# A mixture-of-experts stage rewritten: experts as row tiles without a spread buffer, a gather that writes PSUM with a step of four, and result copies that add the bias

## The chip, the cores and the metric

The kernel runs on one core of one Trainium2 chip. The metric is the device time of one launch in microseconds (us), as the median of several runs; lower is better. PE is the matmul engine (TensorE), DVE the vector engine, ACT the scalar engine, POOL is GpSimd and SP the queue that issues the DMAs.

## The reference, cut to what matters

The input x has 16 sequences of 512 tokens and 256 channels, all in fp32. Four RWKV layers run first; the change does not touch them. Then follows a mixture of experts that is computed like this (32 experts `e` times 4 sets `s`, groups of `g` = 32 neighbouring tokens):

```python
grouped = x.reshape(b, s // g, g, d)                     # 256 groups of 32 tokens
logits = jnp.einsum('bntd,des->bntes', grouped, Wc) + bc + tie
perm = (logits == jnp.max(logits, axis=-3, keepdims=True))   # each (e, s) picks one token of each group
permuted = jnp.einsum('bntd,bntes->bnesd', grouped, perm)    # the gather
inner = relu(jnp.einsum('bnesd,esdf->bnesf', permuted, W1) + b1)     # 256 -> 32
result_permuted = jnp.einsum('bnesf,esdf->bnesd', inner, W2) + b2    # 32 -> 256
result = jnp.einsum('bnesd,bntes->bntd', result_permuted, perm)
```

The input of this part is the layer normalised x, and its result is added to x.

## The kernel before, in words

`rwkv_moe` calls `layers` (lines 57 to 672) and then `experts` (lines 675 to 1087). Every engine has its own stream of instructions, written out by hand and tied to the others by semaphores; nothing reorders the work of one engine. `experts` handles the 16 sequences in two chunks of eight (`Fori(0, CHUNKS)`), and a chunk has 128 groups of tokens (`NG`). A chunk goes through four stages, one after the other:

- **Gather** (PE lines 818 to 861, ACT 942 to 970, DVE 996 to 1043). For each sequence `s`, DVE adds, normalises (`norm`, lines 998 to 1015, with a power on POOL in its middle) and turns logits into the 0/1 matrix (`choose`, lines 1017 to 1027). PE transposes and computes logits. `gather(c, s, r)`, called for r = 0 and 1, multiplies 32 tokens by 128 choices on a row tile of the array (32 rows by 128 columns): 16 matmuls for a call, each in two passes in the trace, since they are fp32. Row tile `g` writes bank `4 + g` of PSUM. A call covers two of the four token tiles and both channel blocks. Then four copies of 128x512 (ACT line 966 for g = 0, 1, DVE line 1039 for g = 2, 3) bring the banks into `perm_x[channel, cb, es, n]`, n being the group. Group number n changes fastest in `perm_x`, and a bank holds it in another order, so each copy writes single floats, 512 bytes apart. DVE runs in the order norm(s+2), its copies of r = 0, choose(s+1), its copies of r = 1. PE's next `gather` waits for all four copies (`gat_act`, `gat_dve`).
- **W1** (PE line 890, DVE line 1049). Column tiles (128 rows by 32 columns) give `inner`, 32 rows for each of the four sets, with bias and ReLU on DVE. The weights stream through a ring of two buffers (`ring`, issued on SP at line 761).
- **W2** (PE line 907). To use the whole array, each expert's `inner` is spread into a block diagonal matrix `spread[128, 4 x 128]` in `work`: DVE clears `work` (line 1045, one MEMSET), and ACT (line 976) and DVE (line 1054) copy two sets each, 32x128 a copy. One expert then takes two matmuls of 128x512. Two experts are one step `q` (16 steps in a chunk), which fills four banks while the other four are emptied. ACT (line 987) and DVE (line 1064) empty two banks each into `res_t[channel, n, cb, es]`, again one float at a time, 1024 bytes apart. `res_t` takes the place of `perm_x`.
- **Back** (PE lines 915 to 935, DVE 1068 to 1085). For each of 32 token tiles `t`: eight transposes out of `res_t` (`back(t)`, line 920), two DVE additions of the bias `b2` into `res` (line 1080, 128x512 each), four matmuls with the 0/1 matrix (line 932, column tiles), and a DVE addition to x (line 1073). `back(t + 1)` is issued ahead of the matmuls of `t`.

## Time and profile before

| | |
|---|---|
| median of 3 runs | 3467.31 us (3467.19 to 3469.79) |
| profiled execution, device time | 3464.62 us |
| its span, first to last instruction | 3462.7 us, mean granted TensorE clock 0.968 |
| busy over the span | PE 3212.3 us (93%), PE weight loads 2397.9 us, DVE 3000.0 us, ACT 1649.5 us |
| `experts` in the trace | about 2960 us to 3462.7 us |

In the views below, times are microseconds from the start of the span, a duration marked "mean ns" is that of one instruction, and L907 is line 907 of the kernel. In a timeline row the first number is the start, the second the time that the row covers, and the bracket holds the idle time before it on that engine and what ended it. Two instructions of one engine can overlap by some 0.1 us, so two starts in a row, not a duration, give the pace.

### The profile page before, as it was taken

What the parts mean: (1) busy time and instruction counts of PE and PEld (TensorE: products, weight loads), DVE (VectorE), ACT (ScalarE), POOL (GpSimd) and SP (SyncE); (2) the same over time, 40 slices, a digit from 0 to 9 for tenths busy, and PEclk for the clock granted to TensorE, in tenths of its full rate; (3) what the DMA queues carried; (4) which work ended last, traced back from release to release, by engine and by line L of the source; (5) the groups of instructions that cost most, each with busy time, mean ns of one, the idle gap of its engine ahead of it and who ended that gap; (6) DMA issues with size and microseconds to landing.
All of it is one profiled execution on the core that took longest, in us unless ns stands there. A gap on an engine that the chain in (4) does not pass through costs nothing. (4 is left out here: it accounts for less than half of the span.)

```text
span 3462.7 us, 44285 instructions
## 1 busy us (share of the span) xinstructions
PE 3212.3 (93%) x15360; PEld 2397.9 (69%) x15360; DVE 3000.0 (87%) x5381; ACT 1649.5 (48%) x1846; POOL 175.6 (5%) x119
## 2 busy tenths in 40 slices
PE   2899999999999999999999999999999999579579
PEld 1677677777777777777777777777777777355355
DVE  7999999998988888888888888898888884578768
ACT  1444453455555555555555555555555554243352
POOL 1001100100000000000000000000000000000000
PEclk8999999999999999999999999999999999789789
DMA  2000000001100000011000000110000000424423
GB/s 74 13 12 24 24 24 17 19 25 52 37 24 24 24 24 24 24 52 36 24 24 24 24 24 24 51 37 24 24 24 24 24 13 12 143 99 135 130 79 109
DMA packets 116097, 141.23 MB, mean 41 GB/s; under 512 B 4400, under 2 KB 111280, under 8 KB 112944
## 3 DMA queue, kind: packets, MB, share of 16 engines
q1 hardware_dynamic: 116016, 140.14, 12.3%
q8 instruction: 51, 0.84, 0.1%
q14 instruction: 30, 0.25, 0.0%
HBM read 89.80 MB, written 50.33 MB: 40 GB/s over the span
## 5 line engine op out<-in xcount | busy, mean ns | idle before, releaser
L283 PE MATMUL pair<-wcv_w,kf 128*128 128x256 f32 x4096 | 905.1, 379 | 3.7 <-ACT kf L382 3.7
L283 PEld LDWEIGHTS pair<-wcv_w,kf 128*128 128x128 f32 x4096 | 773.2, 190 | 133.4 <-issue 34.1
L275 PE MATMUL pair<-xk_hi,wck_w_hi 128*128 128x512 f32 x1024 | 411.6, 402 | 5.3 <-DVE xk_lo L598 5.3
L275 PE MATMUL pair<-xk_hi,wck_w_lo 128*128 128x512 f32 x1024 | 399.5, 390 | 0.0
L275 PE MATMUL pair<-xk_lo,wck_w_hi 128*128 128x512 f32 x1024 | 399.4, 390 | 0.0
L283 PE MATMUL pair<-wo_w,rw 128*128 128x256 f32 x1024 | 261.8, 414 | 63.6 <-DVE rw L641 63.6
L371 ACT ACTIVATE h<-pair,par 128x512 f32<-128x512 f32 x256 | 185.6, 777 | 264.7 <-PE pair L293 259.3
L415 ACT ACTIVATE th<-pair 128x1024 f32<-128x1024 f32 x64 | 65.7, 1026 | 500.3 <-PE pair L266 500.3
L398 ACT ACTIVATE v_sb<-pair 128x1024 f32<-128x1024 f32 x64 | 65.6, 1025 | 473.2 <-PE pair L266 473.2
L283 PEld LDWEIGHTS pair<-wo_w,rw 128*128 128x128 f32 x1024 | 213.4, 210 | 105.5 <-issue 70.0
L382 ACT ACTIVATE kf<-kf 128x1024 f32<-128x1024 f32 x256 | 271.5, 1060 | 8.1
L380 ACT ACTIVATE kf<-pair 128x1024 f32<-128x1024 f32 x256 | 258.1, 1008 | 3.9 <-PE pair L275 3.9
L524 DVE TENSOR_TENSOR xd<-h 128x1024 f32<-128x1024 f32 x128 | 156.5, 1223 | 97.3 <-ACT h L371 97.3
L266 PE MATMUL pair<-k_x,kvr_w 128*128 128x512 f32 x512 | 232.2, 597 | 4.4 <-DVE k_x L529 4.4
L283 PE MATMUL pair<-wcr_w,xd 128*128 128x256 f32 x1024 | 231.7, 379 | 2.3 <-issue 2.3
L266 PE MATMUL pair<-r_x,kvr_w 128*128 128x512 f32 x512 | 230.4, 593 | 0.3 <-DVE y L568 0.2
L266 PE MATMUL pair<-v_x,kvr_w 128*128 128x512 f32 x512 | 230.2, 592 | 0.0
L275 PEld LDWEIGHTS pair<-xk_hi,wck_w_hi 128*128 128x128 f32 x1024 | 192.9, 188 | 45.2 <-issue 5.7
L448 POOL TENSOR_TENSOR rstd<-ve,eps_pow 128x8 f32<-128x8 f32 x65 | 106.4, 1637 | 2272.3 <-DVE ve L476 2272.3
L275 PEld LDWEIGHTS pair<-xk_hi,wck_w_lo 128*128 128x128 f32 x1024 | 192.6, 188 | 40.4
L275 PEld LDWEIGHTS pair<-xk_lo,wck_w_hi 128*128 128x128 f32 x1024 | 192.9, 188 | 39.7
L283 PEld LDWEIGHTS pair<-wcr_w,xd 128*128 128x128 f32 x1024 | 189.7, 190 | 26.1 <-issue 2.9
(106 smaller groups left out, 5115.5 us busy)
## 6 DMA issues: line engine op xcount, KB each, us to landing
x_mem<-x SPq DMA_DIRECT2D x64, 512.0 KB, 2.9
x<-x_mem SPq DMA_DIRECT2D x48, 512.0 KB, 3.9
xa<-x_mem SPq DMA_DIRECT2D x32, 512.0 KB, 3.9
ring<-w_in SPq DMA_DIRECT2D x16, 1024.0 KB, 4.8
x<-x_in SPq DMA_DIRECT2D x16, 512.0 KB, 3.9
inner<-x_in SPq DMA_DIRECT2D x16, 512.0 KB, 5.6
x_mem<-xa SPq DMA_DIRECT2D x16, 512.0 KB, 6.4
out<-xa SPq DMA_DIRECT2D x16, 512.0 KB, 3.0
```

Of the source, the lines that this page charges most:

```text
L266: last = pe.matmul(pair[:, m, :], w[:, cb, m * P:(m + 1) * P], inp[:, cb, :], start=cb == 0, stop=cb == CB - 1)
L275: last = pe.matmul(pair[:, j, :], w[a][:, cb, m * P:(m + 1) * P], inp[b][:, cb, :], start=cb == 0 and a + b == 0, stop=cb == CB - 1 and (a ...
L283: last = pe.matmul(pair[:, t // 2, (t % 2) * C:(t % 2 + 1) * C], inp[:, b, t * P:(t + 1) * P], w[:, b, :], start=b == 0, stop=b == nb - 1)
L371: last = act.activation(h[a][:, cb, 1:], pair[:, cb, :], ACT.Identity, bias=col(bi, n, cb), scale=col(wi, n, cb))
L380: act.activation(wide, flat(pairs[(j + 3) % 4]), ACT.Relu).then_inc(relu_done, 1)
L382: act.activation(wide, wide, ACT.Square).then_inc(squared, 1)
L398: act.activation(v_sb[:], pairs[1][:], ACT.Identity).then_inc(v_copied, 1)
L415: act.activation(th[:], pairs[0][:], ACT.Tanh, scale=0.5).then_inc(th_ready, 1)
L448: pool.tensor_tensor(rstd[:], ve[:], eps_pow[:], ALU.pow).then_inc(rs, 1)
L524: dve.tensor_tensor(xd[a][:], h[a][:, :, 1:], h[a][:, :, 0:T], ALU.subtract).then_inc(ds_[a], 1)
```

## The change

The gather. A call for `r` now covers one channel block and all four token tiles, and the matmul of token tile `t` writes every fourth column of its bank from column `t`. A bank then holds (es, t) with t fastest. The group number is n = 32 g + 4 s + t in place of 4 (4 s + t) + g, so that a copy reads its bank straight through and writes runs of four floats. ACT makes three of the four copies, DVE one.

W2. `spread`, its clearing, its 256 small copies (lines 976 and 1054, both chunks) and their semaphores go. Each set is a row tile of 32 rows that writes its own bank: eight matmuls of 32x128 for an expert in place of two of 128x512. Each bank is emptied in pieces of 128x128, eight by ACT and eight by DVE for a step q, in place of two pieces of 128x512 for each; every piece adds its `b2`, now laid out by channel.

Back. The transposes read group 32 g + t. The two DVE additions of the bias become two plain copies, one on ACT and one on DVE, with a semaphore of its own each.

```diff
@@ -679,7 +679,6 @@
 
 
     ROWS = E_ * NG // (TT * C)
-    SPREAD = 2 * TT * C // (S_ * NG)
     ctx = ExitStack()
     with ctx:
         def sb(name, shape):
...
@@ -692,7 +691,7 @@
-        b2 = sb("b2", [P, C])
+        b2 = sb("b2", [P, CB, ES])
...
@@ -701,7 +700,6 @@
-        spread = work[:].rearrange("p (b s n) -> p b s n", b=SPREAD, s=S_)
...
@@ -723,9 +721,9 @@
-        zeroed, spread_act, spread_dve = sem("zeroed"), sem("spread_act"), sem("spread_dve")
-        rtd, rc, od, fin = sem("rtd"), sem("rc"), sem("od"), sem("fin")
+        rtd, od, fin = sem("rtd"), sem("od"), sem("fin")
+        rc_act, rc_dve = sem("rc_act"), sem("rc_dve")
...
@@ -851,13 +849,10 @@
                 if k:
                     pe.wait_ge(gat_act, 2 * CH * c + k)
                     pe.wait_ge(gat_dve, 2 * CH * c + k)
-                for t in range(2):
+                for t in range(TT):
                     for g in range(GT):
-                        for cb in range(CB):
-                            last = pe.matmul(banks[4 + g][:, (t * CB + cb) * ES:(t * CB + cb + 1) * ES],
-                                             xi[G * g:G * g + G, s % ROWS, 2 * r + t, cb * P:(cb + 1) * P],
-                                             pT[G * g:G * g + G, s % 2, 2 * r + t, :], start=True, stop=True,
-                                             tile_position=(G * g, 0))
+                        last = pe.matmul(banks[4 + g][:, t::TT], xi[G * g:G * g + G, s % ROWS, t, r * P:(r + 1) * P],
+                                         pT[G * g:G * g + G, s % 2, t, :], start=True, stop=True, tile_position=(G * g, 0))
                 last.then_inc(gat, 1)
 
             with pe.Fori(0, CHUNKS) as c:
...
@@ -896,17 +891,20 @@
                 for q in range(C1):
                     if q % (OCT // 2) == 0:
                         pe.wait_ge(w_loaded, 16 * (2 * NOCT * c + NOCT + q // (OCT // 2)) + 16)
-                    if q >= 2:
+                    if q < 2:
+                        pe.wait_ge(inn, E_ * c + E_ - 8 * (1 - q))
+                    else:
                         pe.wait_ge(res_act, C1 * c + q - 1)
                         pe.wait_ge(res_dve, C1 * c + q - 1)
                     for j in range(2):
                         e = 2 * q + j
-                        pe.wait_ge(spread_act, E_ * c + e + 1)
-                        pe.wait_ge(spread_dve, E_ * c + e + 1)
+                        pe.wait_ge(inn, E_ * c + e + 1)
                         for cb in range(CB):
-                            last = pe.matmul(banks[4 * (q % 2) + CB * j + cb][:],
-                                             w2[:, (e // OCT) % 2, e % OCT, cb * P:(cb + 1) * P],
-                                             spread[:, e % SPREAD].rearrange("p s n -> p (s n)"), start=True, stop=True)
+                            for s in range(S_):
+                                last = pe.matmul(banks[4 * (q % 2) + s][:, (CB * j + cb) * NG:(CB * j + cb + 1) * NG],
+                                                 w2[EF * s:EF * s + EF, (e // OCT) % 2, e % OCT, cb * P:(cb + 1) * P],
+                                                 inner[EF * s:EF * s + EF, e, :], start=True, stop=True,
+                                                 tile_position=(EF * s, 0))
                     last.then_inc(w2d, 1)
 
                 pe.wait_ge(res_act, C1 * (c + 1))
...
@@ -914,18 +912,20 @@
 
                 def back(t):
                     if t >= 2:
-                        pe.wait_ge(rc, 2 * (TD * c + t - 1))
+                        pe.wait_ge(rc_act, TD * c + t - 1)
+                        pe.wait_ge(rc_dve, TD * c + t - 1)
                     for g in range(GT):
                         for cb in range(CB):
                             last = pe.transpose(banks[2 * (t % 2) + g // 2][:, ((g % 2) * CB + cb) * P:((g % 2) * CB + cb + 1) * P],
-                                                res_t[:, GT * t + g, cb, :], ident[:])
+                                                res_t[:, TD * g + t, cb, :], ident[:])
                     last.then_inc(rtd, 1)
 
                 back(0)
                 for t in range(TD):
                     if t + 1 < TD:
                         back(t + 1)
-                    pe.wait_ge(rc, 2 * (TD * c + t) + 2)
+                    pe.wait_ge(rc_act, TD * c + t + 1)
+                    pe.wait_ge(rc_dve, TD * c + t + 1)
                     if t >= 2:
                         pe.wait_ge(fin, TD * c + t - 1)
                     for g in range(GT):
...
@@ -961,32 +961,30 @@
                         channels(s + 1)
                     for r in range(2):
                         act.wait_ge(gat, 2 * (CH * c + s) + r + 1)
-                        for g in range(2):
-                            n0 = GT * (TT * s + 2 * r) + g
-                            last = act.activation(perm_x[:, :, :, n0:n0 + GT + 1:GT].rearrange("p cb es t -> p t cb es"),
-                                                  banks[4 + g][:].rearrange("p (t cb es) -> p t cb es", t=2, cb=CB), ACT.Identity)
+                        for g in range(GT - 1):
+                            n0 = TD * g + TT * s
+                            last = act.activation(perm_x[:, r, :, n0:n0 + TT],
+                                                  banks[4 + g][:].rearrange("p (es t) -> p es t", t=TT), ACT.Identity)
                         last.then_inc(gat_act, 1)
                     if s + 1 < CH:
                         perm_rows(s + 1)
-                act.wait_ge(zeroed, c + 1)
-
-                def spread_low(e):
-                    act.wait_ge(inn, E_ * c + e + 1)
-                    for s in range(S_ // 2):
-                        last = act.activation(spread[EF * s:EF * s + EF, e % SPREAD, s, :], inner[EF * s:EF * s + EF, e, :],
-                                              ACT.Identity)
-                    last.then_inc(spread_act, 1)
-
-                for e in range(SPREAD):
-                    spread_low(e)
+
                 for q in range(C1):
                     act.wait_ge(w2d, C1 * c + q + 1)
-                    for e in range(2 * q + SPREAD, min(2 * q + SPREAD + 2, E_)):
-                        spread_low(e)
-                    for cb in range(CB):
-                        last = act.activation(res_t[:, :, cb, 2 * q * S_:(2 * q + 1) * S_].rearrange("p n s -> p s n"),
-                                              banks[4 * (q % 2) + cb][:].rearrange("p (s n) -> p s n", s=S_), ACT.Identity)
+                    for s in range(S_ // 2):
+                        for j in range(2):
+                            es = (2 * q + j) * S_ + s
+                            for cb in range(CB):
+                                last = act.activation(res_t[:, :, cb, es], banks[4 * (q % 2) + s][:, (CB * j + cb) * NG:(CB * j + cb + 1) * NG],
+                                                      ACT.Identity, bias=b2[:, cb, es:es + 1])
                     last.then_inc(res_act, 1)
+
+                for t in range(TD):
+                    act.wait_ge(rtd, TD * c + t + 1)
+                    if t >= 2:
+                        act.wait_ge(od, TD * c + t - 1)
+                    act.activation(res[:, t % 2, 0:2, :], banks[2 * (t % 2)][:].rearrange("p (g c) -> p g c", g=2),
+                                   ACT.Identity).then_inc(rc_act, 1)
 
         @block.vector
         def _(dve):
...
@@ -1034,35 +1032,27 @@
                         norm(s + 2)
                     for r in range(2):
                         dve.wait_ge(gat, 2 * (CH * c + s) + r + 1)
-                        for g in range(2, GT):
-                            n0 = GT * (TT * s + 2 * r) + g
-                            last = dve.tensor_copy(perm_x[:, :, :, n0:n0 + GT + 1:GT].rearrange("p cb es t -> p t cb es"),
-                                                   banks[4 + g][:].rearrange("p (t cb es) -> p t cb es", t=2, cb=CB))
+                        for g in range(GT - 1, GT):
+                            n0 = TD * g + TT * s
+                            last = dve.tensor_copy(perm_x[:, r, :, n0:n0 + TT],
+                                                   banks[4 + g][:].rearrange("p (es t) -> p es t", t=TT))
                         last.then_inc(gat_dve, 1)
                         if r == 0 and s + 1 < CH:
                             choose(s + 1)
 
-                dve.memset(work[:], 0.0).then_inc(zeroed, 1)
                 for e in range(E_):
                     if e % 4 == 0:
                         dve.wait_ge(w1d, B1 * c + e // 4 + 1)
                     dve.tensor_scalar(inner[:, e, :], banks[4 + (e // 4) % 4][:, (e % 4) * NG:(e % 4 + 1) * NG],
                                       b1[:, e:e + 1], 0.0, ALU.add, ALU.max).then_inc(inn, 1)
-                def spread_high(e):
-                    dve.wait_ge(inn, E_ * c + e + 1)
-                    for s in range(S_ // 2, S_):
-                        last = dve.tensor_copy(spread[EF * s:EF * s + EF, e % SPREAD, s, :], inner[EF * s:EF * s + EF, e, :])
-                    last.then_inc(spread_dve, 1)
-
-                for e in range(SPREAD):
-                    spread_high(e)
                 for q in range(C1):
                     dve.wait_ge(w2d, C1 * c + q + 1)
-                    for e in range(2 * q + SPREAD, min(2 * q + SPREAD + 2, E_)):
-                        spread_high(e)
-                    for cb in range(CB):
-                        last = dve.tensor_copy(res_t[:, :, cb, (2 * q + 1) * S_:(2 * q + 2) * S_].rearrange("p n s -> p s n"),
-                                               banks[4 * (q % 2) + CB + cb][:].rearrange("p (s n) -> p s n", s=S_))
+                    for s in range(S_ // 2, S_):
+                        for j in range(2):
+                            es = (2 * q + j) * S_ + s
+                            for cb in range(CB):
+                                last = dve.tensor_scalar(res_t[:, :, cb, es], banks[4 * (q % 2) + s][:, (CB * j + cb) * NG:(CB * j + cb + 1) * NG],
+                                                         b2[:, cb, es:es + 1], None, ALU.add)
                     last.then_inc(res_dve, 1)
 
                 def add(t):
...
@@ -1076,10 +1066,8 @@
                     dve.wait_ge(rtd, TD * c + t + 1)
                     if t >= 2:
                         dve.wait_ge(od, TD * c + t - 1)
-                    for a in range(2):
-                        dve.tensor_tensor(res[:, t % 2, 2 * a:2 * a + 2, :],
-                                          banks[2 * (t % 2) + a][:].rearrange("p (g c) -> p g c", g=2),
-                                          b2[:].unsqueeze(1).to_broadcast([P, 2, C]), ALU.add).then_inc(rc, 1)
+                    dve.tensor_copy(res[:, t % 2, 2:4, :], banks[2 * (t % 2) + 1][:].rearrange("p (g c) -> p g c", g=2))\
+                       .then_inc(rc_dve, 1)
                     if t:
                         add(t - 1)
                 add(TD - 1)
...
@@ -1123,7 +1111,7 @@
-        "b2_in": a["L0_ffn_b2"].reshape(ES, C),
+        "b2_in": a["L0_ffn_b2"].reshape(ES, CB, P).transpose(2, 1, 0),
```

## Rows read from the trace of the kernel before

**Rows 1.** Busy time by stretch: gather, W1, W2, back of the first chunk.
```profile
core 0: us, PE busy (x) PEld busy (x) DVE busy (x) ACT busy (x) POOL busy (x), PEclk, DMA share, GB/s
2966.20:3074.40 108.20, 61.40 (x642) 44.33 (x642) 83.92 (x184) 46.17 (x56) 8.06 (x8) 0.78 0.39 127
3074.40:3094.90 20.50, 16.15 (x512) 15.09 (x513) 11.33 (x36) 2.48 (x8) 0.00 (x0) 0.93 0.45 157
3094.90:3155.05 60.15, 56.84 (x128) 23.27 (x128) 44.02 (x94) 48.06 (x88) 0.00 (x0) 1.00 0.28 91
3155.05:3209.10 54.05, 52.55 (x512) 33.51 (x512) 51.21 (x97) 0.00 (x0) 0.00 (x0) 0.97 0.55 183
```

**Rows 2.** Timeline of DVE: norm of sequences 2 and 7 in both chunks.
```profile
2986.51 1.22 DVE L1000 TENSOR_TENSOR xa<-xa,inner 128x1024 f32<-128x1024 f32 x1
3044.88 1.22 DVE L1000 TENSOR_TENSOR xa<-xa,inner 128x1024 f32<-128x1024 f32 x1
...
3233.98 1.23 DVE L1000 TENSOR_TENSOR xa<-xa,inner 128x1024 f32<-128x1024 f32 x1
3293.61 1.25 DVE L1000 TENSOR_TENSOR xa<-xa,inner 128x1024 f32<-128x1024 f32 x1
```

**Rows 3.** Timeline of DVE: copies and choose around one norm.
```profile
3043.12 1.93 DVE L1039 COPY big<-bank 128x512 f32<-128x512 f32 x2
...
3050.58 1.86 DVE L1039 COPY big<-bank 128x512 f32<-128x512 f32 x2
3052.29 0.73 DVE L1021 SCALAR_TENSOR_TENSOR perm<-bank,bct 128x512 f32<-128x512 f32 x1
...
3054.38 2.49 DVE L1039 COPY big<-bank 128x512 f32<-128x512 f32 x2
```

**Rows 4.** Groups by line and form; busy us, mean ns of one.
```profile
L1080 DVE TENSOR_TENSOR work<-bank,b 128x512 f32<-128x512 f32 x128 | 82.4, 686 | 3.9 <-PE bank L920 3.9
...
L1039 DVE COPY big<-bank 128x512 f32<-128x512 f32 x64 | 67.6, 1143 | 15.4 <-PE bank L857 15.4
L987 ACT ACTIVATE big<-bank 128x512 f32<-128x512 f32 x64 | 61.4, 1059 | 4.7 <-PE bank L907 4.0
L1064 DVE COPY big<-bank 128x512 f32<-128x512 f32 x64 | 60.9, 1027 | 5.6 <-PE bank L907 4.8
...
L1049 DVE TENSOR_SCALAR inner<-bank,b 128x128 f32<-128x128 f32 x64 | 18.0, 345 | 19.5 <-PE bank L890 19.5
L948 ACT ACTIVATE work<-bank 128x512 f32<-128x512 f32 x32 | 17.4, 601 | 116.8 <-PE bank L825 116.8
```

**Rows 5.** The page's costliest groups: ACT with two pointers, ACT on 1024 elements.
```profile
L371 ACT ACTIVATE h<-pair,par 128x512 f32<-128x512 f32 x256 | 185.6, 777 | 264.7 <-PE pair L293 259.3
L415 ACT ACTIVATE th<-pair 128x1024 f32<-128x1024 f32 x64 | 65.7, 1026 | 500.3 <-PE pair L266 500.3
```

**Rows 6.** Timeline of PE: two fp32r passes of the layers, two gather calls.
```profile
2889.97 0.39 PE L275 MATMUL pair<-xk_lo,wck_w_hi 128*128 128x512 f32 x1
...
2890.20 0.40 PE L275 MATMUL pair<-xk_hi,wck_w_lo 128*128 128x512 f32 x1
...
3041.33 1.29 PE L857 MATMUL bank<-work,inner 32*128 32x128 f32 x32 [3.67 <-DVE big L1039]
...
3069.39 2.27 PE L857 MATMUL bank<-work,inner 32*128 32x128 f32 x32 [2.63 <-ACT big L966]
```

**Rows 7.** Timeline: end of W1 on DVE, start of back on PE.
```profile
3093.15 1.13 DVE L1049 TENSOR_SCALAR inner<-bank,b 128x128 f32<-128x128 f32 x4 [0.62 <-PE bank L890]
...
3155.08 3.10 PE L920 MATMUL bank<-ident,big 128*128 128x128 f32 x16 [2.05 <-ACT big L987]
```

**Rows 8.** Timeline: one token tile of back on PE, where DVE was early.
```profile
3159.12 0.86 PEld L920 LDWEIGHTS bank<-ident,big 128*128 128x128 f32 x8 [0.81 <-DVE work L1080]
...
3160.15 0.16 PEld L932 LDWEIGHTS bank<-work,perm 128*32 128x32 f32 x8 [0.17 <-issue]
...
3160.72 0.86 PEld L920 LDWEIGHTS bank<-ident,big 128*128 128x128 f32 x8 [0.41 <-issue]
```

## The prediction

> **What bounds the kernel now.** I first read the busy times by stretch, to find the stages and the engine that is full in each; then, for every stage, the timeline of that engine, to see whether it has gaps; then the groups by line, for the duration of one instruction. The change touches only the last 500 us. In a chunk the gather takes 108.2 us, W1 20.5, W2 60.2 and back 54.1 [rows 1]. In the gather DVE is busy 83.9 of 108.2 us and PE 61.4; from one norm to the next DVE has no gap but the wait for POOL's power inside norm, so DVE's order of work is the bound. Five norms apart are 58.37 us in the first chunk and 59.63 in the second, 11.80 us a sequence [rows 2]. A sequence is one norm (3044.88 to 3050.58, 5.70), a pair of copies (to 3052.29, 1.71), choose (to 3054.38, 2.09) and a second pair (3043.12 to 3044.88, 1.76; up to 2.3 where ACT starts its pair in the same instant) [rows 2, 3]. In W2 PE is busy 56.8 of 60.2 us [rows 1]: PE is the bound. In back PE (52.6 of 54.1) and DVE (51.2) are both full [rows 1], so it must be asked which comes free.
>
> **W2.** It runs from the end of the last `inner` (3093.15 + 1.13 = 3094.28) to the first transpose of back (3155.08): 60.8 us [rows 7]. PE's 128 records there are 56.84 us, 3.55 us for each of the 16 steps [rows 1]. All that goes. The new matmuls have exactly the form of a gather call: 32 records on four row tiles that write four banks. Such a call took 1.29 us at 2.4 GHz, and 2.27 at the lower clock [rows 6]. So PE no longer bounds; the copies out of PSUM do.
> - ACT, eight pieces of 128x128 a step. 512 contiguous elements take 601 ns [rows 4] and 1024 take 1026 [rows 5], so an element is 0.83 ns and 128 of them 282 ns. Single floats written far apart cost (1059 - 601)/512 = 0.89 ns more each [rows 4], 115 ns for 128. A pointer operand (the bias) costs (777 - 601)/2 = 88 ns [rows 4, 5]. That is 485 ns. In the row with pointers a pair takes 2 x 185.6/256 = 1.45 us [rows 5], so a start follows 0.67 us after the last, 0.10 less than the duration. The pace is then 0.38 us, and a step is 3.05 us. Without any overlap it would be 8 x 0.485 = 3.9.
> - DVE, eight of the same size. The 128x128 form with a pointer takes 345 ns [rows 4], and four of them 1.13 us [rows 7], a pace of 0.26. Scattered writes add (1027 - 686)/512 x 128 = 85 ns [rows 4], so 0.35 us each and 2.8 us a step, below ACT.
> - The spread copies and their waits go; the MEMSET lay beside W1's first matmuls and gives nothing. Each piece waits for `w2d`, but PE fills the other four banks meanwhile and needs 1.3 to 2.3 of 3.05 us, so no copy should find its bank unready.
>
> W2 becomes 0.2 + 16 x 3.05 + 0.2 = 49.2 us, 11.6 less. W1 itself has the same matmuls, the same DVE work and the same loads of weights on SP: zero.
>
> **Gather.** DVE drops from four copies a sequence to two. What one costs depends on whether a run of four floats is priced like a contiguous write or like single floats: no row has such runs. The ends are 686 ns for a contiguous 128x512 (the two-input form) and 1027 for a scattered one [rows 4]. I take the contiguous end: single floats cost about the same 512 bytes apart (1.86/2 = 0.93 us a copy [rows 3]) and 1024 bytes apart (60.9/64 = 0.95 [rows 4]), and about as much on ACT (61.4/64 = 0.96) as on DVE, which looks like a price for each place in memory visited and not for each element. The pace is 0.65 us. A sequence on DVE is then 5.70 + 2.09 + 2 x 0.65 = 9.1. What is late next: PE must do two gather calls, transposes and logits in that time. After the r = 0 copy the second call runs 0.15 + 1.3 us and lies under choose (2.09); ACT's three copies (2 x 0.48 + 0.60 = 1.6 us by the contiguous price [rows 4]) and the first call of the next sequence lie under norm. I allow 0.15 us for the waits that show: 9.25, 2.55 less than 11.80, and 12.7 us for five sequences. Behind the last norm stand 29.5 us (3044.88 to 3074.40 [rows 1, 2]) in which copies and calls alternate with no norm. Of its six pairs, the first loses 1.06, the last two 2.44 - 1.56 = 0.88 each, the other three about 0.8 each (choose and logits take over): 5.2 us. The gather saves 17.9 us a chunk.
>
> The price on PE: a matmul now writes every fourth column. No row shows one. A pass in fp32 of 512 columns takes 0.44 us (56.84/128 [rows 1]), a pass in fp32r starts 0.23 us after the last [rows 6], so an fp32 pass writes PSUM at about half the rate that the port has shown. I take the step as free; the other ends are double time for a call (2.6 us) and, worst, double time with no overlap among the row tiles. The Trainium skill speaks against me, in Advanced Engine Details and Errata, section Memory Cachelines: PSUM works in lines of 8 bytes, and any access that is not contiguous slows matmuls "significantly"; for SBUF the same section gives 16 byte lines with full speed from two hits on a line, which is the case of the new copies. No run here shows either yet, and the first one is a rival below.
>
> **Back.** DVE gives one of two 686 ns operations to ACT and has slack. But PE needs its own 1.60 us a tile: where DVE had been ready (released by "issue"), the transposes started at 3159.12, the matmuls at 3160.15 and the next transposes at 3160.72 [rows 8]. That is the stage's pace ((3209.1 - 3155.1)/32 = 1.69 with its ends [rows 1]). PE issues the same instructions afterwards, so I count zero. In W2 PE will be less busy and may enter back at 1.2 GHz; it does so now as well (16 transposes in 3.10 us [rows 7]).
>
> **Sum.** 2 x (17.9 + 11.6) = 59 us. Of the profiled execution, 3464.6 - 59.0 = 3405.6 us; that execution lies 2.7 us below the median of the runs, so the forecast is 3408.3 us. Its own uncertainty (ACT's pace 0.34 to 0.41, DVE's copy 0.55 to 0.75) is about 3394 to 3422.
>
> **The rivals.**
> 1. Runs of four cost as much as single floats. DVE's copies are then 0.86 each, ACT's three 2.8 us and in sight: a sequence takes 9.9, the tail loses 1 us. Gather saves 5 x 1.9 + 1 = 10.5 a chunk: 3423. For it: nothing shows the contrary. 12%.
> 2. ACT's small pieces do not overlap (0.485 us each). W2 is 0.4 + 16 x 3.88 = 62.5, 1.7 us longer than now, so the total is 3467.3 - 2 x (17.9 - 1.7) = 3435. For it: the overlap is taken from pieces four times as long, and nothing shows it for 128 elements on ACT. 15%.
> 3. The step in PSUM doubles a call to 2.6 us. DVE's second copy waits 0.7 us in each sequence and the tail's four calls lose 1.3 each: 5 x 0.8 + 5.2 = 9 us a chunk, 3426. This is the mild form of the skill's rule. 12%.
> 4. Slower than before: the step both doubles a pass and undoes the overlap of row tiles. An fp32 pass of 128 columns alone is 0.44/4 = 0.11 us, so a call is 32 x 0.22 = 7 us. PE then bounds the gather: a sequence takes two calls and about 4.1 us of transposes and logits (61.40/8 = 7.7 us of PE a sequence [rows 1], less two calls of 1.3 to 2.3), 18.1 us, and the tail 29.5 - 5.2 + 4 x 5.7 = 47, against 88.5 us now for the same part: +49, less 11.6 in W2, twice: 3542. It decides the sign from a call of about 4.4 us (5 x (2 x 4.4 + 4.1) + 24.3 + 4 x 3.1 = 101 us = 88.5 + 11.6, rounded). 7%.
> 5. Two or three of 1 to 3 at once: 3440 to 3475. 6%, a third of it on each side of no change and within it.
> 6. Back does get faster, or ACT's pace is nearer 0.3: down to 3380. 3%.
> The forecast itself has 45%.
>
> **How the numbers follow.** The likeliest case gives 3408. The range takes in rivals 1 to 3 and the near part of 6: 3385 to 3445. Faster (by over 0.2%, about what a measurement of this kernel can tell from no change): 45 + 12 + 15 + 12 + 3 + 2 = 89%. Within 0.2%: 2%, rounded up to 3. Slower: 7 + 2, less the rounding, 8%.
>
> **What would show it.** DVE's norms 9.2 to 9.3 us apart confirm the gather; the 128x512 copies near 0.6 (ACT) and 0.7 us (DVE) confirm the runs of four, near 1.05 rival 1. A gather call of 32 records in 1.29 us at the full clock says the step is free; 2.6 or 7 us says rival 3 or 4. Steps q 3.05 us apart with ACT without gaps confirm W2; 3.9 is rival 2, and gaps on ACT in W2 would mean that PE was late after all. Back should keep 1.60 us a tile. If W2's PE were slower than a gather call, or the transposes of back changed their pace, the prediction would be wrong in a place that I have counted as settled.

## The result: 0.9761 of the time before

The changed kernel takes 3385.11 us (median of 4 runs, 3383.22 to 3387.58) against 3467.86 for the kernel before: a ratio of 0.9761 with a 95% interval of 0.9744 to 0.9778, some 83 us less. The forecast was 3408 us, 59 us less, and the time lies on the low end of the range (3385); as a ratio it is a hair below it, 0.9761 against 3385/3467.3 = 0.9763. The profiled execution of the changed kernel is the longest of its four (3387.58 us, span 3385.4), that of the kernel before (3464.62) lies below all four of its own; between the two spans lie 77.3 us, and the sum is taken apart on these.

The four stages, in us, read from the timelines of both traces. Gather runs from the first addition in norm to the first matmul of W1, W1 from there to the end of the last `inner`, W2 from there to the first transpose of back, back from there to the next chunk or the end of the span:

| | gather | W1 | W2 | back |
|---|---|---|---|---|
| before, first chunk | 108.2 | 19.9 | 60.8 | 58.3 |
| after, first chunk | 91.2 | 19.9 | 39.8 | 59.9 |
| before, second chunk | 110.5 | 21.4 | 60.9 | 56.6 |
| after, second chunk | 92.3 | 19.7 | 39.6 | 57.6 |
| saved, both | 35.2 | 1.7 | 42.3 | -2.6 |
| forecast | 35.8 | 0 | 23.2 | 0 |

The stages sum to 76.6 us; 0.7 more lie ahead of `experts`. So the gather came as worked out, and W2 gave 19 us more. The 1.7 us of W1 are nothing that the change did: in the experiments with the same W1 it takes 19.6 to 21.7 us (24.0 in one), with waits for the weights of varying length. The lines of the changed kernel that answer to the rows of before follow. First the timeline of DVE with the norms of sequences 2 and 7 in each chunk, as [rows 2]:

```profile
2985.84 1.22 DVE L998 TENSOR_TENSOR xa<-xa,inner 128x1024 f32<-128x1024 f32 x1
3031.80 1.21 DVE L998 TENSOR_TENSOR xa<-xa,inner 128x1024 f32<-128x1024 f32 x1
...
3196.79 1.22 DVE L998 TENSOR_TENSOR xa<-xa,inner 128x1024 f32<-128x1024 f32 x1
3242.88 1.22 DVE L998 TENSOR_TENSOR xa<-xa,inner 128x1024 f32<-128x1024 f32 x1
```

Five norms apart are now 45.96 and 46.09 us, 9.2 a sequence (11.80 before; 9.25 forecast). They give 12.4 and 13.5 us (12.7 forecast), the part behind the last norm 4.7 in each chunk (5.2 forecast). The groups by line, as [rows 4], show why: the copies of the gather (lines 966 and 1037) cost what a contiguous copy costs (598 ns against 601 in [rows 4], 686 against 692 in line 1069 below), and W2's pieces (978 and 1054) are new.

```profile
L978 ACT ACTIVATE big<-bank,b 128x128 f32<-128x128 f32 x256 | 76.1, 551 | 42.9 <-PE bank L904 42.2
L1054 DVE TENSOR_SCALAR big<-bank,b 128x128 f32<-128x128 f32 x256 | 75.7, 495 | 3.4 <-PE bank L904 2.3
...
L966 ACT ACTIVATE big<-bank 128x512 f32<-128x512 f32 x96 | 50.4, 598 | 56.2 <-PE bank L854 55.9
L1069 DVE COPY work<-bank 128x512 f32<-128x512 f32 x64 | 44.3, 692 | 39.6 <-PE bank L919 39.6
L854 PE MATMUL bank<-work,inner 32*128 32x128 f32 x1024 | 44.0, 315 | 24.6 <-DVE big L1037 18.7 <-ACT big L966 3.4 <-ACT work L955 2.2
...
L1037 DVE COPY big<-bank 128x512 f32<-128x512 f32 x32 | 21.9, 686 | 17.6 <-PE bank L854 17.6
```

A piece of W2 lasts 551 ns on ACT and 495 on DVE, longer than the 485 and 430 that I had worked out. But 256 of them on ACT fill only 76.1 us, 0.297 us each: they overlap by almost half, and not by the 0.1 us that I had given as the overlap of two instructions. The timeline of W2's start shows the pace and the clock:

```profile
3075.42 1.13 DVE L1046 TENSOR_SCALAR inner<-bank,b 128x128 f32<-128x128 f32 x4 [0.62 <-PE bank L885]
3076.50 2.07 PE L904 MATMUL bank<-inner,ring 32*128 32x128 f32 x64 [1.15 <-DVE inner L1046]
3077.74 12.56 ACT L978 ACTIVATE big<-bank,b 128x128 f32<-128x128 f32 x42 [21.21 <-PE bank L904]
...
3082.74 1.17 PE L904 MATMUL bank<-inner,ring 32*128 32x128 f32 x32 [1.05 <-ACT big L978]
...
3085.03 1.17 PE L904 MATMUL bank<-inner,ring 32*128 32x128 f32 x32 [1.12 <-ACT big L978]
...
3087.32 2.09 PE L904 MATMUL bank<-inner,ring 32*128 32x128 f32 x32 [1.12 <-ACT big L978]
...
3089.60 2.09 PE L904 MATMUL bank<-inner,ring 32*128 32x128 f32 x32 [0.19 <-ACT big L978]
3092.22 2.09 PE L904 MATMUL bank<-inner,ring 32*128 32x128 f32 x32 [0.52 <-ACT big L978]
3094.51 2.09 PE L904 MATMUL bank<-inner,ring 32*128 32x128 f32 x32 [0.20 <-ACT big L978]
```

While a call takes 1.17 us the steps are 2.29 us apart, which is 8 pieces at 0.285 us. At 3087 the clock has fallen to 1.2 GHz (granted 0.50 from there to 3100), a call takes 2.09 us, and every second step is 2.62 us. Back starts at the lower clock too, and then keeps its pace, as in [rows 8], although DVE now waits:

```profile
3116.31 3.65 PE L919 MATMUL bank<-ident,big 128*128 128x128 f32 x16 [3.27 <-ACT big L978]
...
3121.92 0.16 PEld L932 LDWEIGHTS bank<-work,perm 128*32 128x32 f32 x8 [0.17 <-issue]
...
3122.49 0.86 PEld L919 LDWEIGHTS bank<-ident,big 128*128 128x128 f32 x8 [0.41 <-issue]
...
3123.51 0.16 PEld L932 LDWEIGHTS bank<-work,perm 128*32 128x32 f32 x8 [0.17 <-issue]
3123.62 0.60 ACT L986 ACTIVATE work<-bank 128x512 f32<-128x512 f32 x1 [1.00 <-PE bank L919]
3123.62 0.69 DVE L1069 COPY work<-bank 128x512 f32<-128x512 f32 x1 [0.57 <-PE bank L919]
3124.08 0.86 PEld L919 LDWEIGHTS bank<-ident,big 128*128 128x128 f32 x8 [0.41 <-issue]
```

The first 16 transposes of back in the second chunk, in the kernel before and in the changed one:

```profile
3406.14 1.94 PE L920 MATMUL bank<-ident,big 128*128 128x128 f32 x16 [2.05 <-ACT big L987]
...
3327.85 3.65 PE L919 MATMUL bank<-ident,big 128*128 128x128 f32 x16 [3.24 <-ACT big L978]
```

### The profile page after: what moved, and what is told of

Read it like the earlier page. It is cut to its first block and busy times, and to the rows that moved or that the text cites. A ratio compares the mean times of both kernels' runs of the same rounds, so it can differ in the third digit from the quotient of the medians.

```text
span 3385.4 us, 45883 instructions
## 1 busy us (share of the span) xinstructions
PE 3142.1 (93%) x16128; PEld 2387.8 (71%) x16128; DVE 2903.9 (86%) x5347; ACT 1645.5 (49%) x2006; POOL 175.4 (5%) x119
## 5 line engine op out<-in xcount | busy, mean ns | idle before, releaser
L415 ACT ACTIVATE th<-pair 128x1024 f32<-128x1024 f32 x64 | 65.5, 1024 | 501.0 <-PE pair L266 501.0
L275 PEld LDWEIGHTS pair<-xk_lo,wck_w_hi 128*128 128x128 f32 x1024 | 192.8, 188 | 39.6
```

The costliest lines, as they stand in the source:

```text
L275: last = pe.matmul(pair[:, j, :], w[a][:, cb, m * P:(m + 1) * P], inp[b][:, cb, :], start=cb == 0 and a + b == 0, stop=cb == CB - 1 and (a ...
L415: act.activation(th[:], pairs[0][:], ACT.Tanh, scale=0.5).then_inc(th_ready, 1)
```

## The experiments

### One part alone

In the first the new gather is put into the kernel before, in the second the old gather into the changed one (the edits here and below are shortened to what matters):

```diff
 first: the kernel before with
+                        last = pe.matmul(banks[4 + g][:, t::TT], xi[G * g:G * g + G, s % ROWS, t, r * P:(r + 1) * P],
+    ACT: perm_x[:, r, :, n0:n0 + TT] for g = 0, 1, 2;  DVE: the same for g = 3;  n0 = TD * g + TT * s
-                                                res_t[:, GT * t + g, cb, :], ident[:])
+                                                res_t[:, TD * g + t, cb, :], ident[:])
 second: the changed kernel with these lines the other way round
```

> The kernel before with the new gather alone (its copies, and the new number of a group; spread, W2 and the biased back stay old). Theory (the stages follow one another, so their savings add, and the trace of the changed kernel has 17.0 and 18.2 us less in its two gathers): 35 us off 3467, so 3432, W2 and back unchanged at 60.8 and 58.3. Rival (part of the gather's gain came from what W2 or back leave behind, the clock above all): under 28 us, 3440 or more.

> The changed kernel with the old gather (old copies and old number of a group), so W2 and back alone are new. Theory (savings add): W2 21 us less in each chunk, back 1 to 1.6 us more, about 40 us off, 3427. Rival (what my prediction had): 23 us off, 3444; or the two parts help each other, and this one alone gives under 33 us.

Measured: the gather alone 3430.26 us, a ratio of 0.9899 (0.9883 to 0.9916); W2 and back alone 3424.82, 0.9886 (0.9869 to 0.9902); the kernel before, beside them, 3464.63. The stages moved as in the changed kernel: gather 91.2 and 92.9 us with W2 at 60.7 and 60.8 in the first, W2 40.0 and 39.8 with the gather at 109.9 and 108.7 in the second. The product of the ratios is 0.9786, the changed kernel's 0.9761; the difference of 0.0025 lies within what the three intervals (0.0017 to each side) leave open together. So the savings add, and 23 us for W2 was too low by itself.

### What the gather's copies and its step in PSUM cost

Both edits let a gather matmul write 128 columns side by side. Then the copies either read with a step and write the same runs of four, or read straight through and write single floats:

```diff
-                        last = pe.matmul(banks[4 + g][:, t::TT], xi[...]
+                        last = pe.matmul(banks[4 + g][:, t * ES:(t + 1) * ES], xi[...]
 read with a step (ACT and DVE):
-    perm_x[:, r, :, n0:n0 + TT], banks[4 + g][:].rearrange("p (es t) -> p es t", t=TT)
+    perm_x[:, r, :, n0:n0 + TT], banks[4 + g][:].rearrange("p (t es) -> p es t", t=TT)
 write singles (ACT and DVE):
+    perm_x[:, r, :, n0:n0 + TT].rearrange("p es t -> p t es"), banks[4 + g][:].rearrange("p (t es) -> p t es", t=TT)
```

> The changed kernel, but each gather matmul writes 128 columns side by side, and the copies read PSUM with a step of 128 floats to write the same runs of four. Theory (PSUM has room for a step on either side): no change against the changed kernel, 3385, a call of 32 records in 1.17 us, copies 0.60 and 0.69 us. Rival A (a step in PSUM costs the reader): copies at 0.9 to 1.1 us, 3395 to 3405. Rival B (the step costs the matmul, hidden in 1.17 us): the call gets shorter than 1.17 us, by up to half, and the whole up to 4 us faster.

> The changed kernel, but each gather matmul writes 128 columns side by side and the copies read the bank straight through, so that they write single floats 512 bytes apart, as in the kernel before. Three copies stay on ACT and one on DVE. Theory (a run of four is priced as a contiguous write, a single is not): copies 1.0 to 1.1 us in place of 0.60 and 0.69, norms 9.9 in place of 9.0 to 9.3 us apart, each gather 7 to 11 us longer, 3400 to 3407. Rival (what counts is that DVE makes one copy in place of two): norms within 0.3 us of the changed kernel's, under 6 us in all.

Measured: 3388.11 us, 0.9776 (0.9759 to 0.9792), for the read with a step, and 3405.03, 0.9825 (0.9809 to 0.9842), for single floats. The groups by line, read with a step first:

```profile
L966 ACT ACTIVATE big<-bank 128x512 f32<-128x512 f32 x96 | 50.4, 597 | 56.2 <-PE bank L854 55.9
L854 PE MATMUL bank<-work,inner 32*128 32x128 f32 x1024 | 43.9, 315 | 24.6 <-DVE big L1037 18.7 <-ACT big L966 3.4 <-ACT work L955 2.2
...
L1037 DVE COPY big<-bank 128x512 f32<-128x512 f32 x32 | 21.9, 685 | 17.6 <-PE bank L854 17.6
```

Single floats:

```profile
L966 ACT ACTIVATE big<-bank 128x512 f32<-128x512 f32 x96 | 92.5, 1101 | 42.5 <-PE bank L854 42.5
L854 PE MATMUL bank<-work,inner 32*128 32x128 f32 x1024 | 43.0, 310 | 44.4 <-ACT work L955 21.8 <-DVE big L1037 14.6 <-ACT big L966 8.0
...
L1037 DVE COPY big<-bank 128x512 f32<-128x512 f32 x32 | 35.6, 1113 | 22.2 <-PE bank L854 22.2
```

A step of four columns in PSUM costs nothing on either side: PE is busy 44.0 us with it and 43.9 without, the copies last 598 and 686 ns or 597 and 685. The order of writes in SBUF costs 500 ns on ACT and 430 on DVE for 512 elements; the two gathers take 100.5 and 99.9 us in place of 91.2 and 92.3. That is 16.9 of the 35.2 us saved, so about half of the gather's gain is the runs of four. The rest came with the other differences that stay in this kernel: DVE makes two copies a sequence and not four, and a call takes 1.17 us and not 1.29. The experiment with ACT's copies below bears out the first, the second was not tested by itself. The kernel could have had the runs of four with the reads stepped and no step in the matmul.

### What sets the pace of W2's pieces

Two looks, each at one execution. The first leaves out ACT's bias, so half of the results lack it; the second lets each piece write its 128 results side by side, which gives them in another order:

```diff
 first:
-                                                      ACT.Identity, bias=b2[:, cb, es:es + 1])
+                                                      ACT.Identity)
 second:
-    ACT and DVE: res_t[:, :, cb, es]
+    ACT and DVE: perm_x[:, cb, es, :]
```

> The changed kernel with ACT's pieces in W2 without the bias operand (the bias of sets 0 and 1 is left out); DVE's pieces keep it. Its clearest reading is the pace of ACT in W2. Theory (the pointer's 88 ns lie under the piece before, so they never were in the pace, and this is one of the two places where my 0.38 us went wrong): pieces shorter by some 0.09 us each, but the step q stays at 2.28 us where PE is early, W2 39.5 to 40. Rival (the pointer is in the pace and ACT alone bounds): W2 shorter by up to 16 x 8 x 0.09 = 11 us, or by as much as DVE then allows.

> The changed kernel, but every piece of W2 writes its 128 results side by side in the same memory (so the order of the results is another, and what back reads is permuted). The same number of pieces, elements and pointers. Theory (a piece's pace is 128 x 1.7 ns of scattered writes and 0.07 us more): the pace falls from 0.285 to 0.18 us or a little over, the step from 2.28 to about 1.5 us, until PE's call (1.2 us at 2.4 GHz, 2.1 at 1.2 GHz) bounds; W2 27 to 36 us. Rival (a fixed time per instruction sets the pace): the step stays within 0.2 us of 2.28.

Measured: 3386.63 us and W2 39.2 and 39.3 us without the bias (39.8 and 39.6 with it), 3381.59 us and W2 35.5 and 36.0 with contiguous pieces. Groups and timeline of PE, without the bias first:

```profile
L1054 DVE TENSOR_SCALAR big<-bank,b 128x128 f32<-128x128 f32 x256 | 74.4, 473 | 3.9 <-PE bank L904 3.2
L978 ACT ACTIVATE big<-bank 128x128 f32<-128x128 f32 x256 | 74.0, 552 | 46.1 <-PE bank L904 45.8
```
```profile
3081.35 1.24 PE L904 MATMUL bank<-inner,ring 32*128 32x128 f32 x32 [1.85 <-DVE big L1054]
3083.59 4.32 PE L904 MATMUL bank<-inner,ring 32*128 32x128 f32 x64 [1.01 <-DVE big L1054]
```

Contiguous pieces:

```profile
L978 ACT ACTIVATE big<-bank,b 128x128 f32<-128x128 f32 x256 | 67.3, 465 | 45.5 <-PE bank L904 45.4
L1054 DVE TENSOR_SCALAR big<-bank,b 128x128 f32<-128x128 f32 x256 | 67.1, 342 | 4.1 <-PE bank L904 4.0
```
```profile
3092.91 1.17 PE L904 MATMUL bank<-inner,ring 32*128 32x128 f32 x32 [1.10 <-ACT big L978]
3094.98 1.17 PE L904 MATMUL bank<-inner,ring 32*128 32x128 f32 x32 [0.90 <-ACT big L978]
```

The pointer is not in the duration (552 ns without it, 551 with it); I had expected the duration to fall by 90. In the pace it can hardly be seen: the steps at full clock are 2.24 to 2.29 us in place of 2.29, under 0.01 us a piece of the 0.088 in my sum. But PE is now released by DVE and no longer by ACT, which has eight short waits within W2 where it had none; so DVE bounds here, and ACT's own pace without the pointer is not measured. And contiguous writes shorten a piece by 86 ns on ACT and 153 on DVE, but the step only from 2.29 to 2.07 us, a pace of 0.26. My theory for the second look (scattered writes make up most of the pace) fell: it is the rival, a nearly fixed time for each instruction of this size, that holds, with 0.03 us on top for scattered writes.

Two more looks, again at one execution each, tell whose pace that is. They move one of the four banks from DVE to ACT, or from ACT to DVE:

```diff
-                    for s in range(S_ // 2):            (ACT)
-                    for s in range(S_ // 2, S_):        (DVE)
+                    for s in range(3):                  or range(1)
+                    for s in range(3, S_):              or range(1, S_)
```

> The changed kernel, but ACT empties three of the four banks of a step in W2 (12 pieces of 128x128) and DVE one (4 pieces). It tells which engine set the step of 2.28 us. Theory A (ACT's own pace is 0.285 us, the two engines are level by chance): a step of 12 x 0.285 = 3.4 us, W2 56 to 58 us, 3420. Theory B (ACT's own pace is 0.07 + 128 x 0.83 or x 1.7 ns, 0.18 to 0.29, and DVE set the step): 2.2 to 2.5 us at the fast end, W2 37 to 41. My prediction's 0.38 would be 4.6 us a step.

> The changed kernel, but DVE empties three of the four banks of a step in W2 (12 pieces) and ACT one (4 pieces). Theory A (DVE's own pace is about 0.285 us too): 3.4 us a step, W2 56 to 58, 3420. Theory B (ACT set the step): 12 pieces at a DVE pace of 0.2 are 2.4 us, W2 about 40. My prediction's 0.35 would be 4.2 us a step, W2 69.

Measured: 3405.63 us and W2 51.1 and 51.3 us where ACT has twelve, 3408.89 us and W2 51.2 and 51.6 where DVE has. From the timeline of the first:

```profile
3090.81 2.09 PE L904 MATMUL bank<-inner,ring 32*128 32x128 f32 x32 [0.94 <-ACT big L978]
3092.97 1.29 DVE L1054 TENSOR_SCALAR big<-bank,b 128x128 f32<-128x128 f32 x4 [1.71 <-PE bank L904]
3093.91 2.09 PE L904 MATMUL bank<-inner,ring 32*128 32x128 f32 x32 [1.00 <-ACT big L978]
3096.06 1.32 DVE L1054 TENSOR_SCALAR big<-bank,b 128x128 f32<-128x128 f32 x4 [1.80 <-PE bank L904]
3097.01 2.09 PE L904 MATMUL bank<-inner,ring 32*128 32x128 f32 x32 [1.01 <-ACT big L978]
```

And of the second:

```profile
3093.00 2.09 PE L904 MATMUL bank<-inner,ring 32*128 32x128 f32 x32 [1.02 <-DVE big L1054]
3095.15 1.25 ACT L978 ACTIVATE big<-bank,b 128x128 f32<-128x128 f32 x4 [1.86 <-PE bank L904]
3096.10 2.09 PE L904 MATMUL bank<-inner,ring 32*128 32x128 f32 x32 [1.02 <-DVE big L1054]
```

Both steps are 3.10 us for twelve pieces: 0.26 us a piece on ACT and 0.26 on DVE. Neither theory named that number (0.285, or one engine much faster). The engines are level, each near 0.26. In the 3.10 us the other engine is busy for only 1.3. A piece of DVE lasts 0.46 us in the first of the two, so four of them follow each other by (1.32 - 0.46)/3 = 0.29 us; if the busy engine's pace is the same for that time, its remaining eight pieces take (3.10 - 4 x 0.29)/8 = 0.24. That the two slow each other by some 0.04 us a piece when both write scattered floats is worked out so, not measured by itself.

### A fuller PE in W2

```diff
+                        for s in range(S_):
+                            last = pe.matmul(banks[4 * (q % 2) + s][:, CB * j * NG:(CB * j + 1) * NG],   # cb = 0 once more
+                                             w2[EF * s:EF * s + EF, (e // OCT) % 2, e % OCT, 0:P], ...
```

> The changed kernel with four matmuls more for each expert in W2, which write the values of the first four once more (12 for 8), so PE has half as much again to do. Theory (in W2 the granted clock falls to 1.2 GHz because PE is idle half the time, a call then takes 2.1 us, every second step loses 0.3 us, and back starts at the lower clock; fuller, PE keeps 2.4 GHz, where 1.5 calls take 1.75 of 2.28 us): steps of 2.28 throughout, W2 2 us shorter and back 1 to 1.5 us shorter in each chunk, 6 us in all, 3379. Rival (the clock falls all the same): 1.5 calls take 3.1 us at the lower clock, and W2 is 10 us longer, 3405.

Measured: 3381.62 us (3378.06 to 3389.1), a ratio of 0.9755 (0.9739 to 0.9772), not to be told from the changed kernel. The trace shows the mechanism and its small worth. Busy times of the same stretch, changed kernel, then with the filler:

```profile
3080.00:3115.00 35.00, 25.41 (x448) 21.88 (x448) 34.49 (x118) 34.66 (x118) 0.00 (x0) 0.65 0.41 133
```
```profile
3080.00:3115.00 35.00, 24.91 (x759) 22.32 (x756) 33.68 (x119) 33.68 (x119) 0.00 (x0) 1.00 0.45 150
```

The granted clock (the third number from the end) is 0.65 without the filler and 1.00 with it, and the steps are 2.29 us throughout. W2 is 1.0 and 0.7 us shorter, back 0.4 and 0.6, less than the 2 and 1 to 1.5 expected: the first call is longer too, and the clock falls in back's first transposes (granted 0.50 from 3120 to 3122; 16 of them still take 3.42 us).

### Two versions that are faster

The first edit empties two banks with one instruction in W2, in runs of two floats, and puts the bias back into back as DVE's two additions. The second lets ACT make all four copies of the gather for the first six sequences of a chunk:

```diff
 first:
+        twos = [ctx.enter_context(nc.psum_tensor(f"two{a}", [P, 2, 512], F32)) for a in range(4)]
+                            last = act.activation(res_t[:, :, cb, es:es + 2],
+                                                  twos[2 * (q % 2)][:, :, (CB * j + cb) * NG:(CB * j + cb + 1) * NG].rearrange("p s n -> p n s"),
+                                                  ACT.Identity)                 (DVE: es + 2 and the other two banks)
 second:
-                        for g in range(GT - 1):                                 (ACT)
+                        for g in range(GT if s + 2 < CH else GT - 1):           (ACT; DVE copies in the last two sequences alone)
```

> The changed kernel, but in W2 one instruction empties two sets at once: it reads two banks and writes runs of two floats, 4 pieces of 256 for each engine and step in place of 8 of 128; the bias moves back to DVE's two additions in back, as in the kernel before. Theory (a run of two already pays most of the price of a place only once; back is bound by PE's 1.60 us a tile, so DVE's second addition costs nothing): ACT needs 4 x 0.3 = 1.2 us a step, so PE bounds at 1.3 (2.4 GHz) to 2.3 us (1.2 GHz); W2 22 to 36 us in place of 39.7, back the same, 3350 to 3378. Rival A (two engines that write the same 16 bytes get in each other's way, or stepping over PSUM banks is slow): 0.45 us a piece or more, no gain. Rival B (back was bound by DVE after all and the changed kernel hid it): back 2 us or more longer in a chunk.

> The changed kernel, but for the first six sequences of a chunk ACT makes all four copies of a call, and DVE makes none (the last two sequences keep three and one). Theory (in the gather DVE's order of work is the bound, and a DVE copy is 0.6 us of it): norms 7.8 to 7.9 us apart in place of 9.0, five of them in a chunk, so 5 to 7 us off each gather, 3372 to 3376 in all. Rival (PE's chain of two calls, transposes and logits comes next and shows at once): norms 8.5 us or more apart, under 5 us in all.

> Both edits together: ACT makes all copies of the first six sequences, W2 is emptied in runs of two floats from two banks at once, and back adds the bias on DVE. Theory (different stages, so the gains add): the 3354 us of the second edit less the 10 to 13 of the first, 3341 to 3345. Rival: the first edit is worth nothing, 3354.

Measured: runs of two 3354.11 us, 0.9678 (0.9662 to 0.9694); ACT's copies 3371.76, 0.9724 (0.9708 to 0.9740); both 3339.84, 0.9637 (0.9621 to 0.9653). In the first W2 takes 24.8 us in both chunks. Its groups and PE's timeline, with the first transposes of back as the last row:

```profile
L1061 DVE TENSOR_TENSOR work<-two,b 128x512 f32<-128x512 f32 x128 | 82.3, 686 | 3.0 <-PE two L919 3.0
...
L1045 DVE COPY big<-two 128x256 f32<-128x256 f32 x128 | 44.2, 427 | 5.1 <-PE two L905 4.1
L976 ACT ACTIVATE big<-two 128x256 f32<-128x256 f32 x128 | 41.8, 464 | 49.9 <-PE two L905 49.6
```
```profile
3096.12 1.17 PE L905 MATMUL two<-inner,ring 32*128 32x128 f32 x32 [0.62 <-DVE big L1045]
3097.46 1.17 PE L905 MATMUL two<-inner,ring 32*128 32x128 f32 x32 [0.16 <-issue]
3099.02 1.17 PE L905 MATMUL two<-inner,ring 32*128 32x128 f32 x32 [0.40 <-DVE big L1045]
...
3103.16 1.94 PE L919 MATMUL two<-ident,big 128*128 128x128 f32 x16 [1.63 <-DVE big L1045]
```

Twice the elements cost 44.2/128 = 0.345 us on DVE in place of 75.7/256 = 0.296, a step is 1.45 us (two steps from 3096.12 to 3099.02 are 2.9), and PE keeps its clock (granted 1.00 in W2). Back takes 55.9 and 56.5 us with DVE's two additions, less than the changed kernel's 59.9 and 57.6, at the same 1.59 us a tile: the change had gained nothing a tile by moving one of them to ACT. In the second the norms are 7.81 us apart where they were 9.01, 1.2 less, just DVE's two copies, and the gathers take 84.5 and 83.6 us. These are 15.4 us less, of which the median shows 13: in the profiled execution W1 takes 24.0 and 22.0 us, with 6.2 us of waits for the weights in place of 3.0. The two edits add up (0.9678 x 0.9724/0.9761 = 0.9641 against 0.9637).

## Why the prediction was off

**The bound now.** Right for each stage. DVE's order of work bound the gather: two copies less on DVE, and two cheaper ones, gave 2.6 us a sequence, and the next two (in the version with ACT's copies) 1.2 more.

**Gather.** Right in mechanism and size: 35.2 us saved, 35.8 worked out. The contiguous end for a run of four was the right one (598 and 686 ns; single floats in the same place 1101 and 1113), so rival 1 is out as a description of this kernel. As a price it was near: it would have cost 15 us by the sum (3423), and single floats cost 20 us in the experiment. The step in PSUM is free, by the two kernels with and without it; rivals 3 and 4 are out. The rule of the Trainium skill that I had set against the forecast (Advanced Engine Details and Errata, Memory Cachelines: access in PSUM that is not contiguous slows matmuls) does not show here for fp32 passes at a step of four floats, and the measurement decides. Its other half, full speed in SBUF from two hits on a line, agrees with the runs of four. No contiguous 128x256 copy stands beside the runs of two; they fit too, in that 256 elements in runs of two last 464 ns on ACT, no more than 128 contiguous ones (465). A call took 1.17 us and not 1.29; it does so too without the step, where only the order of the matmuls is new, so that is its likely cause.

**W2.** The mechanism held: the copies bound W2, and of ACT's 42.9 us of idle time before its pieces 42.2 lie at the start of the two W2 stages. The step that failed is the term for ACT's pace: "The pace is then 0.38 us, and a step is 3.05 us." It measured 0.285 us and 2.29 us. DVE's term, 0.35 us and 2.8 us a step, was too high in the same way, and would have been the bound if ACT's alone had been put right. I had built the duration of a piece from parts and taken off an overlap of 0.10 us, read from instructions of 512 elements. The duration was even too low (485 worked out, 551 measured), but the overlap between short pieces is 0.27 us, and the price of scattered writes and of the pointer lies for the most part under the neighbour: without the pointer the pace falls by under 0.01 us, as far as DVE lets it be seen, and with contiguous writes by 0.03 us and not by 0.12. So 16 x (3.05 - 2.45) = 9.6 us a chunk were missing, 19 in all, 2.45 being the mean of the steps at the lower clock. At that clock a call of 2.09 us shows in a step of 2.29, though not in one of 3.10 (the runs with twelve pieces), so the sum was right to leave it out at its own pace of 3.05. A row of before had the right answer: DVE's 128x128 form on contiguous writes, four in 1.13 us [rows 7], a pace of 0.26, which the contiguous pieces and the runs with twelve pieces then found on either engine; I had added 85 ns of scattered writes to it. Rival 2, no overlap, was on the wrong side altogether, and rival 6, which held the measured case ("ACT's pace is nearer 0.3"), had 3%.

**Back.** Right that PE bounds it at 1.60 us a tile and that the copy on ACT gives nothing a tile. Counting zero missed 1.6 and 1.0 us. The 29 tiles from the third group of eight transposes to the last take 46.2 us in both kernels and both chunks, so the difference lies at the two ends. At the start PE comes in at 1.2 GHz in the changed kernel: 16 transposes take 3.65 us in both chunks, where they took 3.10 in the first [rows 7] and only 1.94 in the second, and the third group starts 4.62 us after the first in place of 4.07 and 3.04. That is 0.6 and 1.6 us. So "it does so now as well" was true of the first chunk alone. In the version with runs of two the clock stays up, 16 transposes take 1.94 us, and the same distance is 3.05 us in both chunks. At the end, the first chunk has 1.0 us more from the last transposes to the first norm of the next chunk (9.07 against 8.03), during which DVE is idle; in the filler run the view names the DMA of x as what ends that wait, in these two it names nothing, so its cause stays open. The second chunk ends the launch and has 0.6 us less there (6.72 against 7.34), all that the copy on ACT can have brought.

**The range** reached 3385 on the low side and was set there by a case of 3%, while three rivals on the high side had 39%. The unknown that was widest, the pace of an instruction form that the trace did not have, was bounded below only by 0.34.

## What to carry to other kernels

Price many short instructions by the distance between starts of the nearest form of the same size, not by a sum of durations: at 128 elements a copy out of PSUM took 0.26 to 0.29 us on either engine here, nearly whatever its pointer and its write pattern; at 512 elements single floats cost 0.43 to 0.50 us more than runs of four. So lay a copy out so that it writes two or four floats side by side and let the PSUM side take the steps, and merge short copies over banks. And when an engine is freed, ask which engine bounds that stage: moving back's addition to ACT was worth 0.6 us at the most, moving DVE's copies of the gather's first six sequences to ACT 13 us.

## What the runs showed of the hardware that I had not expected

- A step of four floats in PSUM is free both for fp32 matmuls on four row tiles (44.0 against 43.9 us for 1024 records) and for the engines that read (597 and 685 ns against 598 and 686).
- A copy of 128x256 in runs of two, read from two banks in turn, fills 0.345 us on DVE, 0.05 more than one of 128x128 in single floats (0.296).
- ACT and DVE have the same pace on 128x128 pieces out of PSUM: 12 pieces in 3.10 us on each.
- ACT's bias operand did not lengthen a 128x128 piece (551 ns with, 552 without), though 512 elements with two pointers last 176 ns longer than a plain copy of 512 [rows 4, 5].
